# Coefficients applied straight from PSUM in the last expert layer, and a norm's moments taken earlier in the first one

## The chip, the cores and the metric

The kernel runs on one core of a Trainium2 chip. The metric is the device time of one execution in microseconds (us), the median of several runs. A core has five engines that work side by side: TensorE multiplies matrices into PSUM, VectorE (DVE in the rows) does elementwise work and reductions, ScalarE (ACT) does activations with a scale and a bias, GpSimd (POOL) does elementwise work on SBUF alone, and SyncE (SP) issues DMAs. Each runs its own instruction list in order, and they wait for one another on semaphores.

## The reference, cut to what matters

A residual stream x of 8 sequences x 512 tokens x 128 channels passes through four layers. Each layer is `x = x + layernorm(layer(layernorm(x)))`:

1. blocked attention, 2. a mixture of 8 SwiGLU experts (top 2) and a shared expert, 3. an RWKV block, 4. a mixture of 15 ReLU experts (top 3) and a shared expert.

The change touches layers 2 and 4. Layer 4 is

```
shared = relu(xt @ sW1 + sb1) @ sW2 + sb2
probs  = softmax(xt @ router_W + router_b); top_p, top_i = top_k(probs, 3)
cw     = zeros(n, 15); cw[n, top_i] = top_p
h      = relu(einsum('nd,edh->neh', xt, eW1) + eb1)
routed = einsum('ned,ne->nd', einsum('neh,ehd->ned', h, eW2) + eb2, cw)
out    = shared + routed
```

All 15 experts are computed for all tokens. An expert's coefficient is zero where it was not chosen and is never negative, so that `relu(z + b) * c` equals `relu((z + b) * c)`.

## The kernel before, in words

**Shapes.** Work goes sequence by sequence: b = 0 to 7, 512 tokens each. Products are held as 128 hidden channels x 512 tokens, one PSUM bank each. To keep float32 accuracy, each operand is split into a high part (rounded to the matmul's format) and a low part (the rest), and one product is three matmuls: high x high, high x low, low x high.

**Layer 4, `relu_experts_layer` (stage of about 661 to 914 us).** For each sequence there are 16 steps i: the shared expert (i = 0) and 15 experts. A step passes through these hands:

- TensorE, `first_product_of` (lines L861 to L863): three matmuls of W1 into one of two PSUM banks (`hidden_bank`).
- ScalarE, `relu` (L1366): `hidden = relu(bank + b1)`, from PSUM to SBUF.
- VectorE, `weigh` (L1490): `weighed = hidden * coefs`, two SBUF inputs; left out for i = 0.
- ScalarE, `take_high` (L1378): `weighed_high`, the high part.
- `take_low` (L1311): `weighed_low = weighed - weighed_high`; even steps on VectorE, odd ones on GpSimd.
- TensorE, `second_product` (L1435): three matmuls of W2, added up over the steps in `sum_bank`. TensorE does it four steps after the first product (LAG = 4).

`hidden` and `weighed` have four slots, `weighed_high` and `weighed_low` eight. Between the steps stands other work of the sequence. VectorE: the moments of the next-but-one sequence at i = 1 (`r.take_moments`), the router of the next one at i = 2, 4, 5, 6 (`shift`, `divide`, `take_top`, `split_coefs`), the moments of the previous one's output at i = 8 (`out_moments`, L42 to L50) and its normalization at i = 11 (`out_apply`, L63). GpSimd: `split_x` at i = 3, the powers of two norms (`take_power`, L91, L94, L56) at i = 5 and 7, and the addition to x at i = 11 (`add`, L1334). ScalarE: `copy_sum` (L1382), the transposed x, the exponents, and the next-but-one sequence's normalization at i = 12 to 15. SyncE stores the coefficients (`keep`) and spreads them to all partitions with three DMAs a sequence (`spread`, L1248), into four slots of five experts.

**Layer 2, `swiglu_experts_layer` (about 290 to 445 us).** Five steps a sequence. TensorE makes a gate and an up product; ScalarE takes `tanh` (L1054); VectorE makes two `scalar_tensor_tensor` (L1161, L1171), each with one input in PSUM and one in SBUF; GpSimd multiplies by the coefficient (L1013); TensorE's `down` (L1124) adds up. At the end of a sequence, VectorE takes the moments of the previous output and then those of x for sequence b + 2; GpSimd takes both powers; ScalarE, after `tanh` of step 4, does `normalize(b + 2)` and then `out_apply(b - 1)`, and only then `tanh` of step 0 of the next sequence.

The order of each engine is that of the code; nothing reorders it.

`Norm` normalizes with one VectorE instruction per tile of 128 tokens (subtract, multiply). `NormOnAct`, which the other norms use, has VectorE take one more small value (minus the mean), GpSimd one more small product (shift = minus mean x rstd), and ScalarE apply scale and bias.

## Time and profile before

| | |
|---|---|
| Time, three runs | 923.37, 924.31 (median), 926.42 us |
| The profiled execution | 924.5 us, span 922.8 us (first to last instruction) |
| TensorE's mean granted clock | 0.908 of full |
| Busy: PE, DVE, ACT, POOL | 715.8, 696.6, 499.4, 470.3 us |

Span and own time of the profiled execution differ by 1.7 us. Busy times are sums over four layers with different limits, so they say little on one of them. In a row of the groups, the time after the bar is the busy sum and the mean of one instruction, then the idle time of its engine just ahead of it and who ended that. Durations of instructions that follow each other overlap by some 0.08 us on VectorE and more on TensorE, so a sum of durations is a little over the busy time.

### The profile page before, as it was taken

Reading aid. Unit: us, or ns where it says so; the run is one execution under the profiler, and the core shown is the slowest. Engines: PE = TensorE matmul, PEld = TensorE weight load, DVE = VectorE, ACT = ScalarE, POOL = GpSimd, SP = SyncE. Lnnn points to the kernel's source line nnn. Section 1 sums busy time; section 2 is a strip of 40 time slices with the busy share of each in tenths; the row PEclk is TensorE's granted clock in tenths of the full one; section 3 lists DMA queues with packets and bytes.
Section 4 is the critical chain, followed back from the end, with each engine's and each line's share of the span. In section 5 each row is a group of like instructions: output and inputs, shape, how many; then the busy total and the mean of one; then the engine's idle time right before and its main releaser. Section 6 shows DMA issues by size and latency. Waiting matters only on the chain. (4 is left out here: it accounts for less than half of the span.)

```text
span 922.8 us, 16422 instructions
## 1 busy us (share of the span) xinstructions
PE 715.8 (78%) x5728; PEld 522.5 (57%) x5728; DVE 696.6 (75%) x1818; ACT 499.4 (54%) x971; POOL 470.3 (51%) x479
## 2 busy tenths in 40 slices
PE   3487898988854877888468888896589888988892
PEld 1265666766643765666235555555467666666671
DVE  5565887787744877678479889887388889888992
ACT  4343555554434433434436666663667776777671
POOL 7433565555453655446344444454445455545552
PEclk9688999999986999899779888896799999999996
DMA  5414332223050112111000000000422443144313
GB/s 144 91 33 92 73 68 53 52 49 71 5 132 24 71 48 70 69 47 47 0 1 1 1 1 0 1 1 0 156 83 112 167 173 121 58 168 173 130 44 91
DMA packets 40530, 62.75 MB, mean 68 GB/s; under 512 B 7864, under 2 KB 32072, under 8 KB 37376
## 3 DMA queue, kind: packets, MB, share of 16 engines
q1 hardware_dynamic: 40448, 61.71, 22.8%
q8 instruction: 45, 0.74, 0.3%
q14 instruction: 37, 0.30, 0.1%
HBM read 46.24 MB, written 2.47 MB: 53 GB/s over the span
## 5 line engine op out<-in xcount | busy, mean ns | idle before, releaser
L1490 DVE TENSOR_TENSOR re_weighed<-re_hidden,re_coefs 128x512 f32<-128x512 f32 x120 | 118.7, 994 | 30.5 <-ACT re_hidden L1366 29.8
L1311 POOL TENSOR_TENSOR re_weighed_low<-re_weighed,re_weighed_high 128x512 fp32r<-128x512 f32 x64 | 88.5, 1383 | 103.7 <-ACT re_weighed_high L1378 103.7
L264 POOL TENSOR_SCALAR_AFFINE_SELECT at_probs<-at_probs 128x512 f32<-128x512 f32 x128 | 81.3, 638 | 103.6 <-ACT at_probs L359 102.5
L579 DVE TENSOR_REDUCE at_neg_max<-bank 128x4 f32<-128x512 f32 x128 | 86.1, 686 | 55.1 <-PE bank L450 54.1
L359 ACT ACTIVATE at_probs<-bank 128x512 f32<-128x512 f32 x128 | 75.8, 595 | 92.7 <-PE bank L476 92.5
L1378 ACT ACTIVATE re_weighed_high<-re_weighed 128x512 fp32r<-128x512 f32 x120 | 75.5, 629 | 52.4 <-DVE re_weighed L1490 52.3
L1366 ACT ACTIVATE re_hidden<-bank,b 128x512 f32<-128x512 f32 x128 | 86.9, 679 | 12.9 <-PE bank L863 12.7
L861 PE MATMUL bank<-rer_x_high,high_w 128*128 128x512 f32 x128 | 57.8, 452 | 14.2 <-PEq L1725 8.8
L1435 PE MATMUL bank<-re_weighed_high,re_high_w 128*128 128x512 f32 x128 | 53.0, 414 | 19.6 <-DVE re_weighed_low L1311 18.8
L1013 POOL TENSOR_TENSOR sw_weighed<-sw_hidden,sw_coefs 128x512 f32<-128x512 f32 x32 | 41.0, 1282 | 51.8 <-DVE sw_hidden L1171 51.6
L445 PE MATMUL bank<-at_mask,ident_bf 128*128 128x512 bf16 x128 | 51.7, 404 | 11.3 <-DVE at_neg_max L579 7.7
L476 PE MATMUL bank<-at_q_rows,at_k_rows 128*128 128x128 bf16 x512 | 49.7, 222 | 7.0 <-DMA at_q_rows<-at_max_partsT 6.1
L450 PE MATMUL bank<-at_k_rows,at_q_rows 96*128 96x128 bf16 x512 | 52.9, 228 | 0.0
L450 PEld LDWEIGHTS bank<-at_k_rows,at_q_rows 96*128 96x128 bf16 x512 | 42.0, 102 | 17.2 <-issue 3.7
L1435 PE MATMUL bank<-re_weighed_high,re_low_w 128*128 128x512 f32 x128 | 51.6, 403 | 0.0
L863 PE MATMUL bank<-rer_x_low,high_w 128*128 128x512 f32 x128 | 51.5, 403 | 0.0
L1435 PE MATMUL bank<-re_weighed_low,re_high_w 128*128 128x512 f32 x128 | 51.4, 402 | 0.0
L862 PE MATMUL bank<-rer_x_high,low_w 128*128 128x512 f32 x128 | 51.2, 400 | 0.0
L1161 DVE SCALAR_TENSOR_TENSOR sw_gated<-sw_tanh_gate,bank 128x512 f32<-128x512 f32 x40 | 27.4, 684 | 28.7 <-ACT sw_tanh_gate L1054 28.4
L1311 DVE TENSOR_TENSOR re_weighed_low<-re_weighed,re_weighed_high 128x512 fp32r<-128x512 f32 x56 | 47.6, 850 | 0.7
L1054 ACT ACTIVATE sw_tanh_gate<-bank 128x512 f32<-128x512 f32 x40 | 23.8, 598 | 42.8 <-PE bank L863 42.8
L476 PEld LDWEIGHTS bank<-at_q_rows,at_k_rows 128*128 128x128 bf16 x512 | 32.8, 98 | 20.1 <-issue 10.0
(297 smaller groups left out, 2003.6 us busy)
## 6 DMA issues: line engine op xcount, KB each, us to landing
re_coefs<-rer_coefs_kept SPq DMA_DIRECT2D x24, 1280.0 KB, 9.1
sw_coefs<-swr_coefs_kept SPq DMA_DIRECT2D x64, 128.0 KB, 2.9
at_q_rows<-at_q SPq DMA_DIRECT2D x48, 128.0 KB
at_k_rows<-at_k SPq DMA_DIRECT2D x48, 128.0 KB
out<-x_tokens SPq DMA_DIRECT2D x1, 2048.0 KB, 8.7
w<-in_L_ffn_eW SPq DMA_DIRECT2D x2, 960.0 KB
at_q_rows<-at_max_partsT SPq DMA_DIRECT2D x48, 8.0 KB, 2.4
x_tokens<-in_L_attn_x SPq DMA_DIRECT2D x1, 256.0 KB, 2.7
```

What stands on the lines that cost most here:

```text
L264: pool.affine_select(out=slot, in_=slot, compare_op=ALU.is_ge, fill=0.0, base=0, pattern=[[0, GROUP], [1, P]], channel_multiplier=-1)\
L359: act.activation(probs[:, n % PROBS, :], key_bank[u % 2][:, :], ACT.Exp, scale=SCALE)\
L445: pe.matmul(bank[:, :], ident_bf[:, :], mask[:, :].rearrange("p (a k) -> p a k", a=1).to_broadcast([P, GROUP, P]), start=True, stop=False, ...
L450: mm = pe.matmul(tile_of(bank, j), q_rows[p][0:MAX_ROW, h, t * P:(t + 1) * P], k_rows[p][0:MAX_ROW, h, t * P:(t + 1) * P], start=False, st ...
L476: mm = pe.matmul(tile_of(key_bank[u % 2], j), k_rows[p][:, h, t * P:(t + 1) * P], q_rows[p][:, h, t * P:(t + 1) * P], start=True, stop=True)
L579: dve.tensor_reduce(neg_max[:, t, g * GROUP:(g + 1) * GROUP], score_bank[u % 2][:, :].rearrange("p (j k) -> p j k", k=P), AX.X, ALU.max, n ...
L861: pe.matmul(out, high, self.x_high[p][:, :], start=True, stop=False)
L1311: engine.tensor_tensor(weighed_low[:, s, :], source[:, i % HIDDEN, :], weighed_high[:, s, :].bitcast(FP32), ALU.subtract).then_inc(done, 1)
L1366: act.activation(hidden[:, i % HIDDEN, :], hidden_bank[i % 2][:, :], ACT.Relu, bias=w["b1"][:, i:i + 1]).then_inc(hidden_done, 1)
L1378: act.activation(weighed_high[:, i % PARTS, :], source[:, i % HIDDEN, :], ACT.Copy).then_inc(high_done, 1)
L1435: mm = pe.matmul(sum_bank[p][:, :], weight["w2"][:, i, :], h[:, s, :], start=False, stop=(i == STEPS - 1 and j == 2), skip_group_check=True)
L1490: dve.tensor_tensor(weighed[:, i % HIDDEN, :], hidden[:, i % HIDDEN, :], coef_slots[slot][:, (i - 1) % GROUP, :], ALU.mult).then_inc(weigh ...
```

## The change

In layer 2, VectorE takes the moments of sequence b + 2 after step 0 and no longer after step 3, and GpSimd takes their power between its first and second `weigh`.

In layer 4:

- `hidden` and ScalarE's `relu` are gone. VectorE's `weigh` reads the first product out of PSUM: `(bank + b1) * coefs`, one `scalar_tensor_tensor` with one PSUM and one SBUF input; for i = 0 a `tensor_scalar` adds the bias. It now stands ahead of `take_low` in its step.
- The relu comes later. For even steps, ScalarE's `take_high` is itself a Relu, and `take_low` on VectorE is `max(weighed, 0) - weighed_high`, a `scalar_tensor_tensor` with two SBUF inputs. For odd steps, ScalarE first clips `weighed` in place with a Relu, waits for that on a semaphore of its own (`clipped`), and then takes the high part; GpSimd's `take_low` is as before.
- The first products have four PSUM banks in place of two, and TensorE waits for `weigh` of four steps before.
- The output's norm is `NormOnAct`: `out_apply` goes from VectorE to ScalarE, at i = 11. GpSimd's `add` goes from i = 11 to i = 13.

Where the order moves: first GpSimd in layer 2, one sequence from its last `weigh` but one (`sw_weighed`) on. `swr_norm` is the norm of x for b + 2, `sw_norm_out` that of the previous output. Before:

```order
L1013 TENSOR_TENSOR sw_weighed<-sw_hidden,sw_coefs 128x512
L91 TENSOR_TENSOR sw_norm_out_rstd<-sw_norm_out_var_eps,minus_half 128x4
L94 TENSOR_TENSOR sw_norm_out_shift<-sw_norm_out_minus_mean,sw_norm_out_rstd 128x4
L91 TENSOR_TENSOR swr_norm_rstd<-swr_norm_var_eps,minus_half 128x4
L94 TENSOR_TENSOR swr_norm_shift<-swr_norm_minus_mean,swr_norm_rstd 128x4
L1013 TENSOR_TENSOR sw_weighed<-sw_hidden,sw_coefs 128x512
L1005 TENSOR_TENSOR x_tokens<-x_tokens,sw_yn 128x512
```

After, the same engine from a sequence's first `weigh` on:

```order
L1013 TENSOR_TENSOR sw_weighed<-sw_hidden,sw_coefs 128x512
L91 TENSOR_TENSOR swr_norm_rstd<-swr_norm_var_eps,minus_half 128x4
L94 TENSOR_TENSOR swr_norm_shift<-swr_norm_minus_mean,swr_norm_rstd 128x4
L1013 TENSOR_TENSOR sw_weighed<-sw_hidden,sw_coefs 128x512
L817 TENSOR_TENSOR swr_x_low<-swr_xnT,swr_x_high 128x512
L1013 TENSOR_TENSOR sw_weighed<-sw_hidden,sw_coefs 128x512
L91 TENSOR_TENSOR sw_norm_out_rstd<-sw_norm_out_var_eps,minus_half 128x4
L94 TENSOR_TENSOR sw_norm_out_shift<-sw_norm_out_minus_mean,sw_norm_out_rstd 128x4
L1013 TENSOR_TENSOR sw_weighed<-sw_hidden,sw_coefs 128x512
L1005 TENSOR_TENSOR x_tokens<-x_tokens,sw_yn 128x512
```

The pair for `swr_norm` has left the place behind `sw_norm_out`, where ScalarE waits for it, and stands between the first two `weigh`.

Second, VectorE in layer 4, from `take_low` of step 4 to step 11. `re_weighed` is `weigh`, `re_weighed_low` is `take_low`. Before:

```order
L1311 TENSOR_TENSOR re_weighed_low<-re_weighed,re_weighed_high 128x512
L1490 TENSOR_TENSOR re_weighed<-re_hidden,re_coefs 128x512
L892 TENSOR_TENSOR rer_coef<-rer_probs,rer_left 128x60
L1490 TENSOR_TENSOR re_weighed<-re_hidden,re_coefs 128x512
L1311 TENSOR_TENSOR re_weighed_low<-re_weighed,re_weighed_high 128x512
L1490 TENSOR_TENSOR re_weighed<-re_hidden,re_coefs 128x512
L42 BN_STATS re_norm_out_stats<-bank 128x6 x4
L48 BN_AGGR re_norm_out_moments<-re_norm_out_stats 128x2 x4
L50 TENSOR_SCALAR re_norm_out_var_eps<-re_norm_out_moments 128x4
L1490 TENSOR_TENSOR re_weighed<-re_hidden,re_coefs 128x512
L1311 TENSOR_TENSOR re_weighed_low<-re_weighed,re_weighed_high 128x512
L1490 TENSOR_TENSOR re_weighed<-re_hidden,re_coefs 128x512 x2
```

After:

```order
L1311 SCALAR_TENSOR_TENSOR re_weighed_low<-re_weighed,re_weighed_high 128x512
L892 TENSOR_TENSOR rer_coef<-rer_probs,rer_left 128x60
L1493 SCALAR_TENSOR_TENSOR re_weighed<-bank,b,re_coefs 128x512 x2
L1311 SCALAR_TENSOR_TENSOR re_weighed_low<-re_weighed,re_weighed_high 128x512
L42 BN_STATS re_norm_out_stats<-bank 128x6 x4
L48 BN_AGGR re_norm_out_moments<-re_norm_out_stats 128x2 x4
L50 TENSOR_SCALAR re_norm_out_var_eps<-re_norm_out_moments 128x4
L82 TENSOR_SCALAR re_norm_out_minus_mean<-re_norm_out_moments 128x4
L1493 SCALAR_TENSOR_TENSOR re_weighed<-bank,b,re_coefs 128x512 x2
L1311 SCALAR_TENSOR_TENSOR re_weighed_low<-re_weighed,re_weighed_high 128x512
L1493 SCALAR_TENSOR_TENSOR re_weighed<-bank,b,re_coefs 128x512 x2
L1311 SCALAR_TENSOR_TENSOR re_weighed_low<-re_weighed,re_weighed_high 128x512
```

`weigh` stands in pairs, the second one ahead of `take_low`; its input is the bank. One small instruction (minus the mean) is added, and the four `re_yn` of step 11, which followed the last row shown of before, are gone from this engine.

The diff, cut to its core:

```
@@ experts of layer 2: GpSimd
                     weigh(b, 1)
+                    if b + 2 < SEQS:
+                        r.norm.take_power(pool, b + 2)
                     weigh(b, 2)
...
                         norm_out.take_power(pool, b - 1)
-                    if b + 2 < SEQS:
-                        r.norm.take_power(pool, b + 2)
@@ VectorE
-                        if b + 2 < SEQS and i == 3:
+                        if b + 2 < SEQS and i == 0:
                             r.take_moments(dve, b + 2)
@@ experts of layer 4
-        hidden_bank, sum_bank, out_bank = banks[1:3], banks[5:7], banks[7]
+        hidden_bank, sum_bank, out_bank = banks[1:5], banks[5:7], banks[7]
-        norm_out = Norm(sb, sem, "norm_out", minus_half, x_loaded)
+        norm_out = NormOnAct(sb, sem, "norm_out", minus_half, x_loaded, yn_done)
@@ take_low
-            source = hidden if i == 0 else weighed
-            engine.tensor_tensor(weighed_low[:, s, :], source[:, i % HIDDEN, :], weighed_high[:, s, :].bitcast(FP32),
-                                 ALU.subtract).then_inc(done, 1)
+            if i % 2 == 0:
+                low = engine.scalar_tensor_tensor(out=weighed_low[:, s, :], in0=weighed[:, i % HIDDEN, :], scalar=0.0,
+                                                  in1=weighed_high[:, s, :].bitcast(FP32), op0=ALU.max,
+                                                  op1=ALU.subtract)
+            else:
+                low = engine.tensor_tensor(weighed_low[:, s, :], weighed[:, i % HIDDEN, :],
+                                           weighed_high[:, s, :].bitcast(FP32), ALU.subtract)
+            low.then_inc(done, 1)
@@ GpSimd
-                        if not first and i == 11:
+                        if not first and i == 13:
                             add(b - 1)
@@ ScalarE
-                def relu(b, i, first):
...
                 def take_high(b, i, first=False):
                     n = b * STEPS + i
+                    act.wait_ge(weighed_done, n + 1)
+                    if i % 2 == 1:
+                        act.activation(weighed[:, i % HIDDEN, :], weighed[:, i % HIDDEN, :], ACT.Relu)\
+                           .then_inc(clipped, 1)
+                        act.wait_ge(clipped, n // 2 + 1)
                     if not first or i >= PARTS:
                         act.wait_ge(summed, n + 1 - PARTS)
+                    act.activation(weighed_high[:, i % PARTS, :], weighed[:, i % HIDDEN, :], ACT.Relu).then_inc(high_done, 1)
...
+                        if not first and i == 11:
+                            out_apply(b - 1)
@@ TensorE
-                    if not first or i >= 2:
-                        pe.wait_ge(hidden_done, b * STEPS + i - 1)
+                    if not first or i >= HIDDEN:
+                        pe.wait_ge(weighed_done, b * STEPS + i + 1 - HIDDEN)
@@ VectorE
+                def weigh(b, i, first):
+                    n, slot = b * STEPS + i, (b * GROUPS + (i - 1) // GROUP) % SLOTS
+                    dve.wait_ge(first_product, n + 1)
+                    if not first or i >= HIDDEN:
+                        before = n - HIDDEN
+                        dve.wait_ge((low_even_done, low_odd_done)[i % 2], before // 2 + 1)
+                    u, z = weighed[:, i % HIDDEN, :], hidden_bank[i % HIDDEN][:, :]
+                    if i == 0:
+                        dve.tensor_scalar(u, z, w["b1"][:, 0:1], None, ALU.add).then_inc(weighed_done, 1)
+                        return
...
+                    dve.scalar_tensor_tensor(out=u, in0=z, scalar=w["b1"][:, i:i + 1],
+                                             in1=coef_slots[slot][:, (i - 1) % GROUP, :], op0=ALU.add, op1=ALU.mult)\
+                       .then_inc(weighed_done, 1)
@@ body
                     for i in range(STEPS):
+                        weigh(b, i, first)
                         if i >= 2 and i % 2 == 0:
                             take_low(dve, b, i - 2, first, low_even_done)
-                        if i >= 1:
-                            weigh(b, p, i, first)
...
-                        if not first and i == 11:
-                            out_apply(b - 1, second)
```

## Rows read from the trace of the kernel before

**Rows 1.** Layer 4 by stretch: us, busy PE, PEld, DVE, ACT, POOL; clock, DMA, GB/s.

```profile
661.60:702.65 41.05, 36.86 (x149) 27.89 (x150) 31.03 (x72) 29.95 (x52) 20.09 (x13) 0.89 0.45 161
...
733.09:763.77 30.68, 26.70 (x119) 20.05 (x119) 27.59 (x68) 22.41 (x43) 17.58 (x13) 1.00 0.35 130
856.00:883.50 27.50, 24.79 (x107) 18.81 (x107) 25.41 (x54) 19.80 (x36) 15.21 (x11) 1.00 0.38 144
883.50:906.60 23.10, 20.67 (x81) 14.74 (x79) 18.01 (x31) 14.45 (x26) 12.69 (x9) 0.93 0.00 1
```

**Rows 2.** Whom TensorE waited for, 661 to 907 us: total us, times, longest.

```profile
PE bank L1435 <- DVE re_weighed_low L1311: 18.8, 16, 2.7
PE bank L861 <- ACT re_hidden L1366: 5.4, 6, 1.0
```

**Rows 3.** Costliest groups of the page, layers 2 and 4.

```profile
L1490 DVE TENSOR_TENSOR re_weighed<-re_hidden,re_coefs 128x512 f32<-128x512 f32 x120 | 118.7, 994 | 30.5 <-ACT re_hidden L1366 29.8
L1311 POOL TENSOR_TENSOR re_weighed_low<-re_weighed,re_weighed_high 128x512 fp32r<-128x512 f32 x64 | 88.5, 1383 | 103.7 <-ACT re_weighed_high L1378 103.7
...
L1378 ACT ACTIVATE re_weighed_high<-re_weighed 128x512 fp32r<-128x512 f32 x120 | 75.5, 629 | 52.4 <-DVE re_weighed L1490 52.3
L1366 ACT ACTIVATE re_hidden<-bank,b 128x512 f32<-128x512 f32 x128 | 86.9, 679 | 12.9 <-PE bank L863 12.7
...
L1161 DVE SCALAR_TENSOR_TENSOR sw_gated<-sw_tanh_gate,bank 128x512 f32<-128x512 f32 x40 | 27.4, 684 | 28.7 <-ACT sw_tanh_gate L1054 28.4
...
L1311 DVE TENSOR_TENSOR re_weighed_low<-re_weighed,re_weighed_high 128x512 fp32r<-128x512 f32 x56 | 47.6, 850 | 0.7
```

**Rows 4.** Timeline of layer 4: start, duration, engine, line, operation.

```profile
744.44 2.39 DVE L1490 TENSOR_TENSOR re_weighed<-re_hidden,re_coefs 128x512 f32<-128x512 f32 x2
...
744.76 1.52 POOL L1311 TENSOR_TENSOR re_weighed_low<-re_weighed,re_weighed_high 128x512 fp32r<-128x512 f32 x1
...
748.03 1.37 DVE L1311 TENSOR_TENSOR re_weighed_low<-re_weighed,re_weighed_high 128x512 fp32r<-128x512 f32 x1
748.81 1.74 POOL L1334 TENSOR_TENSOR x_tokens<-x_tokens,re_yn 128x512 f32<-128x512 f32 x1
```

**Rows 5.** Groups by shape, VectorE first, then ScalarE.

```profile
L63 DVE TENSOR_SCALAR re_yn<-bank,re_norm_out_moments,re_norm_out_rstd 128x128 f32<-128x128 f32 x32 | 10.9, 398 | 1.2 <-POOL re_norm_out_rstd L56 1.2
L1972 DVE TENSOR_SCALAR rk_args<-rk_diff,rk_exp_decay 128x512 f32<-128x512 f32 x16 | 7.1, 483 | 0.3
L2024 DVE SCALAR_TENSOR_TENSOR rk_out<-rk_kv_gated,rk_x 128x512 f32<-128x512 f32 x8 | 6.1, 768 | 0.3
...
L100 ACT ACTIVATE sw_yn<-bank,sw_norm_out_shift,sw_norm_out_rstd 128x128 f32<-128x128 f32 x32 | 11.9, 449 | 10.0 <-POOL sw_norm_out_shift L94 10.0
```

**Rows 6.** Timeline around one sequence end in layer 2.

```profile
326.41 0.87 DVE L42 BATCH_NORM_STATS2 swr_norm_stats<-x_tokens 128x6 f32<-128x128 f32 x4
...
328.12 1.01 POOL L91 TENSOR_TENSOR swr_norm_rstd<-swr_norm_var_eps,minus_half 128x4 f32<-128x4 f32 x1 [0.24 <-DVE swr_norm_minus_mean L82]
...
329.20 0.20 POOL L94 TENSOR_TENSOR swr_norm_shift<-swr_norm_minus_mean,swr_norm_rstd 128x4 f32<-128x4 f32 x1
...
329.50 1.65 ACT L100 ACTIVATE swr_xn<-x_tokens,swr_norm_shift,swr_norm_rstd 128x128 f32<-128x128 f32 x4 [4.59 <-POOL swr_norm_shift L94]
...
331.05 1.48 ACT L100 ACTIVATE sw_yn<-bank,sw_norm_out_shift,sw_norm_out_rstd 128x128 f32<-128x128 f32 x4
...
332.43 0.59 ACT L1054 ACTIVATE sw_tanh_gate<-bank 128x512 f32<-128x512 f32 x1
...
333.05 0.69 DVE L1161 SCALAR_TENSOR_TENSOR sw_gated<-sw_tanh_gate,bank 128x512 f32<-128x512 f32 x1 [3.70 <-ACT sw_tanh_gate L1054]
```

**Rows 7.** Busy time by stretch, three sequences of layer 2, columns as in rows 1.

```profile
331.05:350.08 19.03, 14.75 (x87) 11.95 (x86) 14.05 (x50) 7.59 (x19) 10.06 (x10) 0.99 0.17 56
369.65:389.77 20.12, 16.07 (x87) 13.18 (x86) 13.81 (x50) 7.48 (x19) 10.09 (x10) 0.92 0.15 53
409.56:425.52 15.96, 14.00 (x85) 11.60 (x84) 12.82 (x42) 6.03 (x14) 7.66 (x8) 1.00 0.08 27
```

More of the change, by code:

```diff
@@ L1385, in body @@
                     for i in range(STEPS):
-                        relu(b, i, first)
                         if i >= 1:
@@ L1412, in first_product_of @@
                 def first_product_of(b, p, i, first):
[L1413 to L1414 removed]
+                    if not first or i >= HIDDEN:
+                        pe.wait_ge(weighed_done, b * STEPS + i + 1 - HIDDEN)
                     if i == 0:
                         pe.wait_ge(r.x_low_done, b + 1)
[L1417 removed]
+                    r.product(pe, b, p, hidden_bank[i % HIDDEN][:, :], high["w1"][:, i, :], low["w1"][:, i, :])\
                      .then_inc(first_product, 1)
```

38 lines of the change are left out of this document (7 added, 31 removed).

## The prediction

> **What bounds the kernel now.** I read the two layers that the change touches, each by the same four views: the page's groups, busy time by stretch, TensorE's waits, and a timeline of one sequence.
>
> Layer 4, by stretch [rows 1]. A full sequence in the middle takes 30.68 us, and in it TensorE is busy 26.70 and VectorE 27.59, at full clock. So neither is idle much, and TensorE's 4.0 us of idle time are what could be won. TensorE waits 18.8 us for VectorE's low part and 5.4 for ScalarE's relu over the stage [rows 2]. VectorE is slow because of GpSimd: `weigh`, a product of two SBUF tensors, takes 994 ns in the mean, and a `scalar_tensor_tensor` of the same 128x512 with one input in PSUM (L1161) 684, though GpSimd multiplies beside both [rows 3]. The timeline shows how: two `weigh` last 2.39 us while GpSimd takes a low part (1.52), and a low part on VectorE lasts 1.37 behind another one [rows 4]. VectorE and GpSimd hold each other up when both read SBUF.
>
> Layer 2. At a sequence's end ScalarE stands idle 4.59 us until GpSimd has the shift for sequence b + 2, then normalizes it (1.65), then the previous output (1.48), and `tanh` of the next sequence comes only at 332.43; VectorE idles 3.70 us for it [rows 6]. A sequence with this takes 19.03 to 20.12 us; the next to last has no b + 2 and takes 15.96 [rows 7].
>
> **Layer 4, part by part, for one sequence.**
>
> VectorE now: 15 `weigh` x 0.994 = 14.9, 8 low parts x 0.850 = 6.8 [rows 3], the four `re_yn` 10.9 / 8 = 1.4 [rows 5]; of the 27.6 that leaves 4.5 for the router and the moments. After: 16 first operations x 0.684 = 10.9 (the one of i = 0 is a `tensor_scalar` out of PSUM, which no row shows at this size; 483 ns from SBUF and 684 with two inputs bound it, I take the upper), 8 low parts unchanged, 4.5, and 0.1 for the value added. Sum 22.3. The low part is now a `scalar_tensor_tensor` with two SBUF inputs; one of those takes 768 ns beside GpSimd [rows 5] against 850 here, so I leave 850.
>
> The Trainium skill speaks against reading PSUM here: in "VectorE: DVE Perf Modes", section on the TRN2 errata, a VectorE instruction has a fixed part of 120 cycles with a PSUM source and 58 with an SBUF source. At 0.96 GHz that would be some 65 ns more for each of 120 `weigh`, an estimate of 7.7 us more VectorE work; even if all of it came to the end, the sum below would read 902. The 684 ns of L1161, with PSUM, do not show it.
>
> ScalarE: busy 22.4. It loses 16 relus, 86.9 / 8 = 10.9, and gets 8 clips x 0.63 (as L1378) = 5.0 and four `re_yn` 11.9 / 8 = 1.5 [rows 3, 5]; its wait for its own clip costs between nothing and a whole operation, 0.63; I take 0.1 each. Sum 18.8. GpSimd: 17.6 and one small product of 0.2 [rows 1, 6]. All are under TensorE's 26.7, which becomes the bound.
>
> The chain of a step gets shorter: relu 0.68 goes from every step, and in odd ones the clip 0.63 takes its place. From the end of a first product, an odd step needs 0.69 + 0.63 + 0.63 + 1.38 plus hops of some 0.1, about 3.7 us; its second product comes four steps of six matmuls later. A step is 26.7 / 16 = 1.67 us, so 5 to 6 us are there. It is hidden with about 2 us to spare, and four banks are not tight: TensorE waits for `weigh` of four steps before, done long ago.
>
> What is late next: VectorE's bunch at i = 1 to 8. Moments (about 1.5), shift, divide, `take_top` and the output's moments (about 1.6) stand between `weigh`s, 4.5 us of 16 steps' extras in 8 of them, and even low parts and the router's small products still meet GpSimd's low parts, `split_x` and powers of 1.3 to 1.7 us each [rows 4]. Working through one sequence with TensorE at its own pace, `take_top` ends some 14.3 us after the sequence's start, a `weigh` follows, and the low part of step 4 is done at 15.7, or 16.4 behind GpSimd, where TensorE wants it at about 14.7: a wait of 1 to 1.7 us. The later low parts come in time. I take 1.2 us of waits left of the 4.0: 27.9 us, 2.8 less. Both ends: none gained, all 4.0 gained.
>
> Sum for the layer: five full sequences x 2.8 = 14.0. The first stretch (41.05 us, TensorE 36.86) has 4.2 idle; I take 3.0. The next (27.50 and 24.79) has 2.7, I take 1.9; the last (23.10 and 20.67) 2.4, of which the final products' latency stays, I take 1.0 [rows 1]. Together 19.9. In the tail the output's norm stands bare: GpSimd's pair takes 329.40 - 328.12 = 1.28 in place of 1.01 [rows 6], ScalarE's tiles 0.05 each more than VectorE's [rows 5], so +0.4 or 0.5.
>
> **Layer 2.** The moments and powers for b + 2 are long done at the sequence's end. ScalarE can normalize in its idle 4.59 us, and the previous output as soon as its own shift is there, which is before 328.12. So 1.48 from about 328.0: `tanh` of the next sequence at about 329.4 in place of 332.4, 3.0 us earlier. Against this VectorE does the moments (from 326.41 until GpSimd is released at 328.1, some 1.5 on VectorE itself) [rows 6] between its two operations of step 0 and those of step 1, where it now runs without a gap up to the router: 1.5 come back. Net 1.5 to 1.6. A check by another way: the sequence without b + 2 takes 15.96 [rows 7]; with the moments' 1.5 that is 17.5, where the rows have 19.03 and 20.12, so 1.5 to 2.6. The 20.12 had a granted clock of 0.92: with less idle time at the sequence's end it may stay up, which the 19.03 at 0.99 puts at up to 1 us. GpSimd's power lies between `weigh` 1 and 2, where it idles for VectorE. Six sequences have the move; I take 1.9 x 5 and 1.5 for the first: 11.0. Ends: 0 and 3.0 x 6 = 18, 7 to 14 likely.
>
> **Sum.** The profiled execution took 924.5, its span 922.8; the median of the runs is 924.3, so no correction but 0.2. 924.5 - 19.9 - 11.0 + 0.4 = 894.0. I say 894.
>
> **The rivals.**
>
> 1. All waits of TensorE in layer 4 go: VectorE's 22.3 of 26.7 leave slack enough for the bunch. 4.0 x 5 + 4.2 + 2.7 + 1.5 = 28.4, with 11 to 14 in layer 2: 882 to 885. For it: the sum of the work. Against: work of one engine comes in order and bunched.
>
> 2. `weigh` still meets GpSimd, since its coefficients come from SBUF. Then VectorE has 16 x 0.994 + 6.8 + 4.6 = 27.3 and stays the bound; only the relu's 5.4 us of waits go: 924.5 - 5 - 11 = 908. Against: L1161's mean is 684.
>
> 3. Layer 2 gives nothing, as the moments only move and `tanh` ends up waiting for the output's norm or for TensorE: 924.5 - 20 = 905. Against: the 15.96 sequence.
>
> 4. Slower. GpSimd's low part of an odd step and VectorE's of the even one before start at almost the same time (VectorE's behind the first operation two steps on, GpSimd's behind clip and high part: 4.4 and 4.3 us after the even step begins, by the durations above), and if GpSimd is first each time, VectorE's low part lasts a whole GpSimd instruction more: up to 1.74 + 0.69 = 2.4 us. A pair of steps then has 1.2 + 2.4 = 3.6, eight of them 29, with 5.5 to 6.5 of the rest about 35.5, that is +5 a sequence: 924.5 + 38 - 11 = 951. It decides against the change from a mean low part of 2.0 us on; the longest in the rows is 1.37, and a late VectorE runs into the time when GpSimd is free again. The Trainium skill, "SBUF — State Buffer", section "Who interferes with whom", has the port pair as an exclusive lock, held for the whole instruction; the 1.37 agrees with a wait for part of one.
>
> 5. Both gains small, within 0.3% (some 2.8 us, about what a measurement of this kernel can tell from no change).
>
> **How the numbers follow.** The forecast 0.58, rival 1 0.15, rival 2 0.08, rival 3 0.12, rival 4 0.04, rival 5 0.03. Faster is the first four, 0.93; same 0.03, slower 0.04. The forecast's own range is 887 to 902. The range of 8 in 10 reaches over rivals 1 and 3: 882 to 906.
>
> **What would show it.** L1490's successor at 0.68 to 0.70 us in the mean: `weigh` is free of GpSimd; near 0.99 it is rival 2. The distance of `copy_sum` to `copy_sum` in the middle of layer 4: 27.9; 26.7 is rival 1, over 30 rival 2 or 4. The mean of VectorE's low parts: about 0.85; over 2.0 it is rival 4. TensorE's waits for that low part at steps 4 to 9. In layer 2, ScalarE's wait before `swr_xn` gone, `tanh` to `tanh` of a sequence 17.4 to 18, and the moments' 1.5 us directly ahead of step 1. The prediction is wrong if the other two layers move by more than a microsecond or two, or if the sum is right by a gain in one layer that makes up for the other.

## The result

The kernel after the change takes 886.9 us in the median of four runs (885.58 to 888.98), beside 924.8 for the kernel before on the same chip: a ratio of 0.959, 95% interval 0.956 to 0.962. The forecast was 894, its range of 8 in 10 from 882 to 906.

The profiled execution of after took 888.98 us, its span 887.3, so it is the slowest of its four runs. The table sets it beside the profiled execution of before (924.5), cut at the first of layer 4's first products and at the first and the last `copy_sum`.

| part | before | after | difference | forecast |
|---|---|---|---|---|
| start to layer 2's last sequence (its first `tanh`) | 426.91 | 417.96 | -8.95 | -11.0 |
| from there to layer 4's start (last sequence, RWKV layer) | 234.72 | 236.29 | +1.57 | 0 |
| layer 4's first stretch, to the first `copy_sum` | 41.02 | 38.03 | -2.99 | -3.0 |
| five full sequences | 153.32 | 131.54 | -21.78 | -14.0 |
| the next | 27.56 | 25.25 | -2.31 | -1.9 |
| the last | 23.05 | 21.54 | -1.51 | -1.0 |
| tail | 16.2 | 16.7 | +0.5 | +0.4 |

In this pair layer 4 gave 28.6 us, 8.7 more than forecast, and the part with layer 2 gave 2 less. Only the first of the two is clear of the spread between executions. The +1.57 is no effect of the change: over the fourteen profiled executions (before, after and the twelve kernels below) the same stretch took 231.7 to 236.4. The part ahead of it varies too: the first `tanh` of layer 2's last sequence stands at 426.9 in before and at 429.1, 429.5 and 429.8 in three kernels below with the same layer 2, and at 416.5 to 418.2 in after and six kernels with its layer 2. By the means of the two groups this part gave 11.4, and not 8.95.

The groups of layer 4 on the page of after, which answer to [rows 3] (line, engine, operation, tiles, count; busy time, mean ns; idle time before and what ended it):

```profile
L1315 POOL TENSOR_TENSOR re_weighed_low<-re_weighed,re_weighed_high 128x512 fp32r<-128x512 f32 x64 | 87.1, 1360 | 82.3 <-ACT re_weighed_high L1370 67.9
...
L1493 DVE SCALAR_TENSOR_TENSOR re_weighed<-bank,b,re_coefs 128x512 f32<-128x512 f32 x120 | 87.9, 745 | 16.7 <-PE bank L863 15.9
L1370 ACT ACTIVATE re_weighed_high<-re_weighed 128x512 fp32r<-128x512 f32 x128 | 77.7, 627 | 15.6 <-DVE re_weighed L1493 12.5
...
L1365 ACT ACTIVATE re_weighed<-re_weighed 128x512 f32<-128x512 f32 x64 | 40.3, 630 | 46.2 <-DVE re_weighed L1493 46.2
...
L1311 DVE SCALAR_TENSOR_TENSOR re_weighed_low<-re_weighed,re_weighed_high 128x512 fp32r<-128x512 f32 x64 | 60.1, 939 | 0.0
```

`weigh` went from a mean of 994 ns to 745, and the idle time ahead of it from 30.5 us to 16.7: it no longer waits for a relu. The low part went the other way, from 850 to 939. The line's own answer gives the spread of each, minimum, median and maximum in ns:

```profile
L1493 DVE SCALAR_TENSOR_TENSOR re_weighed<-bank,b,re_coefs x120: 734/745/753, 658.0 to 865.4; 128x512 f32<-128x512 f32 x120
```

and of the low part:

```profile
L1311 DVE SCALAR_TENSOR_TENSOR re_weighed_low<-re_weighed,re_weighed_high x64: 673/688/1778, 661.2 to 866.1; 128x512 fp32r<-128x512 f32 x64
```

Not one of 120 `weigh`s was held up; some of the low parts still were, by up to 1.1 us. The first has one tensor input in SBUF and one in PSUM, the second two in SBUF. The Trainium skill, "SBUF — State Buffer", section "Who interferes with whom", has this rule: a VectorE instruction with at most one SBUF input, outside the two-port modes, does not contend with GpSimd, one with two does. The trace agrees on both rows: 753 ns at most, and up to 1778.

Layer 4 by stretch in after (us; busy PE, PEld, DVE, ACT, POOL; clock, DMA, GB/s), to set beside [rows 1]:

```profile
654.25:692.28 38.03, 36.10 (x147) 28.37 (x148) 29.37 (x73) 24.16 (x41) 20.85 (x13) 0.88 0.44 174
...
718.95:745.46 26.51, 25.86 (x119) 20.25 (x119) 23.47 (x65) 19.17 (x39) 16.17 (x14) 1.00 0.38 150
...
823.82:849.07 25.25, 24.03 (x106) 18.80 (x106) 21.62 (x51) 17.06 (x33) 15.20 (x12) 1.00 0.43 157
```

TensorE's waits from 719 to 849 us (total, times, longest), to set beside [rows 2]:

```profile
PE bank L1434 <- DVE re_weighed_low L1311: 3.9, 5, 1.2
PE bank L1444 <- ACT re_sumT L1379: 0.5, 1, 0.5
```

The sequence takes 26.51 us. TensorE does the same 119 matmuls as in before at the same clock, and yet its busy time is 25.86, not 26.70: the forecast took the 26.70 as a floor. Of its 4.0 us of idle time 0.65 is left, a wait for a low part. In before TensorE stopped for VectorE's low part at two places of a full sequence, at the second product of step 4 (1.1 to 1.4 us) and that of step 10 (1.1), and once for the relu. In after only the stop at step 4 comes back in each of the sequences 1 to 6: 0.60, 0.65, 0.72, 0.71, 0.62 and 1.22 us.

In layer 2, the first `tanh`s of the sequences stand at 296.37, 312.13, 333.49, 350.46, 367.42, 384.39, 401.36 and 417.96. The distances are 15.76, **21.36**, 16.97 four times, and 16.60; in before they were 17.90, 18.64, 19.02, 19.57, 20.12, 19.79, 15.98. The first and the middle four are shorter by 2.0 to 3.2 us; the second became longer by 2.7. The last has no move in it: its 0.6 more are no effect of the change, as the kernels below that share its code read 15.95 to 16.60 there. The timeline of the second (start, duration, engine, line, operation):

```profile
312.15 0.28 DVE L1545 TENSOR_SCALAR share_wk<-rwkv_wk,mix_rest 128x128 f32<-128x128 f32 x1
312.30 4.54 POOL L924 TENSOR_TENSOR low_w<-w,high_w 128x2048 fp32r<-128x2048 f32 x1 [0.67 <-ACT high_w L917]
312.34 4.58 DVE L1545 TENSOR_SCALAR share_wv<-rwkv_wv,mix_rest 128x128 f32<-128x128 f32 x1
```

And the waits of that sequence, 312 to 334 us:

```profile
ACT sw_tanh_gate L1054 <- PE bank L863: 10.2, 3, 7.4
...
PE bank L861 <- DVE sw_weighed L1171: 3.6, 1, 3.6
```

An operation of 0.28 us took 4.58, as long as GpSimd's that had begun 0.04 us before it, and behind it in VectorE's list stood the pair L1161 and L1171, which makes the hidden values, so TensorE waited 3.6 and ScalarE 7.4 in one piece. Both operations prepare weights of later layers and neither was touched by the change. In before the four of this line (L1550 there) were through at 313.05, and GpSimd's began at 313.96; the sequence is now shorter, and they meet. TensorE's clock is not the cause: it fell to its lower level (1.2 GHz) for 3.4 us, but only behind the stop, and the distance is the same 21.3 to 21.4 in kernels below whose mean granted clock over it was 0.92, 0.90 and 0.84. The Trainium skill, "SBUF — State Buffer", section "Who interferes with whom", says of `tensor_scalar` that it can take both ports, and that whoever issues first then holds the shared pair for the whole instruction. The trace agrees: 4.54 and 4.58 us.

### The profile page after: what moved, and what is told of

Its sections match the earlier page's. It is cut to its first block and busy times, and to the rows that moved or that the text cites. A ratio compares the mean times of both kernels' runs of the same rounds, so it can differ in the third digit from the quotient of the medians.

```text
span 887.3 us, 16280 instructions
## 1 busy us (share of the span) xinstructions
PE 704.3 (79%) x5728; PEld 525.1 (59%) x5728; DVE 674.0 (76%) x1802; ACT 474.3 (53%) x939; POOL 464.0 (52%) x487
## 5 line engine op out<-in xcount | busy, mean ns | idle before, releaser
L1493 DVE SCALAR_TENSOR_TENSOR re_weighed<-bank,b,re_coefs 128x512 f32<-128x512 f32 x120 | 87.9, 745 | 16.7 <-PE bank L863 15.9
L1370 ACT ACTIVATE re_weighed_high<-re_weighed 128x512 fp32r<-128x512 f32 x128 | 77.7, 627 | 15.6 <-DVE re_weighed L1493 12.5
L1365 ACT ACTIVATE re_weighed<-re_weighed 128x512 f32<-128x512 f32 x64 | 40.3, 630 | 46.2 <-DVE re_weighed L1493 46.2
L445 PE MATMUL bank<-at_mask,ident_bf 128*128 128x512 bf16 x128 | 51.7, 404 | 11.4 <-DVE at_neg_max L579 7.8
L1311 DVE SCALAR_TENSOR_TENSOR re_weighed_low<-re_weighed,re_weighed_high 128x512 fp32r<-128x512 f32 x64 | 60.1, 939 | 0.0
L492 PE MATMUL bank<-at_probs,at_v_wide 128*32 128x128 f32 x1024 | 41.7, 281 | 1.9 <-POOL at_probs L264 1.9
```

The source lines that it names most:

```text
L1311: low = engine.scalar_tensor_tensor(out=weighed_low[:, s, :], in0=weighed[:, i % HIDDEN, :], scalar=0.0, in1=weighed_high[:, s, :].bitcast ...
L1370: act.activation(weighed_high[:, i % PARTS, :], weighed[:, i % HIDDEN, :], ACT.Relu).then_inc(high_done, 1)
L1493: dve.scalar_tensor_tensor(out=u, in0=z, scalar=w["b1"][:, i:i + 1], in1=coef_slots[slot][:, (i - 1) % GROUP, :], op0=ALU.add, op1=ALU.mult)\
```

## The experiments

The layer-4 periods repeat to 0.1 us between kernels whose layer 4 is the same, all but the last (23.05 in before at a granted clock of 0.93, 22.47 in `l2_only` at 1.00), though whole runs differ by several us (before, in these runs, from 921 to 932). So layer 4 is judged by the sum of its **seven periods**, first to last `copy_sum`: 203.93 in before and 178.33 in after. `copy_sum` is ScalarE's and does not fall on the same matmul each time, so a single period is less sure than the sum. Layer 2 is judged by its seven `tanh` distances, which repeat less well where it is as in before: their sum is 131.02 there and 133.0 to 133.2 in three kernels with the same layer 2; as in after it is 120.95 to 121.6. Whole times are medians, ratios against before on the same chip.

### Each half alone

`l4_only`: after, with layer 2's three edits undone.

```diff
...
-                        if b + 2 < SEQS and i == 0:
+                        if b + 2 < SEQS and i == 3:
                             r.take_moments(dve, b + 2)
```

> The change of the last layer alone; the first experts' norm stays where it was in the kernel before. Theory A (read from the trace of after): the last layer gives 28.7 us less and 0.5 more at the tail, so about 896.5 us, and copy_sum to copy_sum in the last layer stays near 26.5. Rival B (the forecast's own sum for this layer): 19.9 less and 0.4 more, 905; then part of the 28.7 would belong to a luckier clock or start. Layer 2's tanh intervals are those of before (17.9 to 20.1).

Measured: 898.4 us, ratio 0.968 (0.963 to 0.973), seven periods 178.29, the first stretch 38.02. Theory A holds: the 28.6 us of layer 4 are its own. The `tanh` distances were expected as in before and are not all: 17.90, 18.62, 21.05, 18.66, 20.02, 19.74, 17.06, in sum 2.0 more with the same code.

`l2_only`: before, with those three edits alone (the same lines the other way).

> The kernel before with only the first experts' norm moved to the beginning of the sequence. Theory A: layer 2 gives about 9 us (four middle intervals 10.6 less, the first 2.1 less, the second 2.7 more because GpSimd's low_w meets VectorE's share_wv), so about 915.5 us. Rival B (the forecast): 11 less, 913.7, with no interval longer than before. Rival C: nothing, 924.5. The last layer's period stays near 30.7.

Measured: 915.5 us, ratio 0.986 (0.981 to 0.991). The `tanh` distances are 15.76, 21.35, 16.98, 16.96, 16.97, 16.97, 15.96, the seven periods 203.25. Theory A: the collision comes with this edit, in whichever kernel. Its 915.5 us is met, but against before on the same chip (928.3) the gain is 12.7 us and not 9. By stretch the two halves are those of after. By whole times they give 29.8 and 12.7 us, together 42.5, beside 37.9 for both; the intervals leave room for that difference.

### Layer 2: the collision

`mix_later`: after, with VectorE's preparation for the RWKV layer, the split of its mixing weights (`share_wk`, `share_wv` and their neighbours), one sequence later.

```diff
                 for b in range(SEQS):
                     body(b, b % 2)
-                    if b == 0:
+                    if b == 1:
                         prepare_next(dve)
```

> The kernel after with VectorE's split of the next layer's mixing weights (share_wv and its neighbours) issued one sequence of layer 2 later. Theory A: the 4.58-us share_wv beside GpSimd's low_w is what makes the second tanh interval 21.4 instead of about 17.0; moved away, that interval is 17 and the kernel 4.3 us faster, 882.6. Rival B: GpSimd's low_w delays whatever short VectorE operation stands there, and the interval stays 19 to 21; the time stays within 1.5 us of 886.9.

Measured: 883.1 us, ratio 0.952 (0.947 to 0.956). The distances are 15.77, 18.14, 18.61, 16.96, 16.98, 16.96, 15.96. The second fell by 3.2, so the collision was the cause of most of the 4.4 that it had over 17.0; but the third rose by 1.6. The seven distances sum to 119.38, 2.2 less than in after, 0.6 of it the last one's; the rest of the 3.8 between the medians is not theirs. VectorE in this kernel where the split stands now:

```profile
328.81 0.15 DVE L1541 TENSOR_SCALAR mix_rest<-rwkv_mix_v 128x1 f32<-128x1 f32 x1
328.88 1.23 DVE L1542 TENSOR_SCALAR share_wv<-rwkv_wv,rwkv_mix_v 128x128 f32<-128x128 f32 x1
...
330.35 1.35 DVE L1542 TENSOR_SCALAR share_wr_ffn<-rwkv_wr_ffn,rwkv_ffn_mix_r 128x128 f32<-128x128 f32 x1
```

and GpSimd in the same stretch:

```profile
328.72 1.31 POOL L1013 TENSOR_TENSOR sw_weighed<-sw_hidden,sw_coefs 128x512 f32<-128x512 f32 x1
330.31 1.30 POOL L1005 TENSOR_TENSOR x_tokens<-x_tokens,sw_yn 128x512 f32<-128x512 f32 x1 [0.28 <-DMA sw_coefs<-swr_coefs_kept]
```

Each of the two lasts until 0.1 us after GpSimd's operation beside it ends (330.03, 331.61). Rival B is refuted, and theory A holds in part: 3.2 of its 4.3 us came off the distance, and some of that went into the next one, where the moved operations meet GpSimd again, at 1.3 us in place of 4.5. What keeps the second distance at 18.1 is not shown.

### Layer 4: banks, norm, relu

`two_banks`: after, with two product banks; TensorE's product i waits for `weigh` i - 2.

```diff
-        hidden_bank, sum_bank, out_bank = banks[1:5], banks[5:7], banks[7]
+        hidden_bank, sum_bank, out_bank = banks[1:3], banks[5:7], banks[7]
...
-                        pe.wait_ge(weighed_done, b * STEPS + i + 1 - HIDDEN)
+                        pe.wait_ge(weighed_done, b * STEPS + i - 1)
```

> The kernel after with two product banks in the last layer instead of four: TensorE's first product i waits for weigh i-2. Theory A (VectorE's queue, with its lows, moments and splits, is up to several operations behind TensorE): copy_sum to copy_sum goes from 26.5 to 28 or more, 10 us or more in all, 897 or more. Rival B: taking the relu out of the chain did it all, and the banks are worth under 0.5 us a sequence: 887 to 890.

Measured: 886.6 us, ratio 0.955 (0.949 to 0.960); seven periods 180.00, 1.7 more than after. Theory A is refuted, rival B holds: 0.24 us a sequence. The first stretch of layer 4 was 1.7 shorter here than in after (36.35 and 38.03), so that the whole times do not show it.

`four_banks`: before, with four banks and nothing else.

```diff
...
-        hidden_bank, sum_bank, out_bank = banks[1:3], banks[5:7], banks[7]
+        hidden_bank, sum_bank, out_bank = banks[1:5], banks[5:7], banks[7]
...
-                        pe.wait_ge(hidden_done, b * STEPS + i - 1)
+                        pe.wait_ge(hidden_done, b * STEPS + i - 3)
...
```

> The kernel before with four product banks in the last layer in place of two, and nothing else: relu stays a ScalarE operation out of PSUM ahead of weigh. Theory A: the banks alone give TensorE up to two more products of lead over the relu, 5.4 us of relu waits in the layer go, and since the low part's wait stays, the seven periods fall from 203.9 to between 198 and 203. Rival B: the bank wait was all, and they fall to 185 or less. Rival C: nothing (within 1 us), since the lead is used up at the low part's wait.

Measured: 927.3 us, ratio 1.000 (0.998 to 1.003); seven periods 203.43, and the 0.5 under before lies in the last period alone (22.46), where `l2_only` with two banks has it too. Rival C: the banks give nothing. These are TensorE's waits over the seven periods, in before (702 to 907 us):

```profile
PE bank L1435 <- DVE re_weighed_low L1311: 15.8, 14, 1.4
PE bank L861 <- ACT re_hidden L1366: 5.4, 6, 1.0
PE bank L848 <- ACT rer_xn L100: 2.0, 5, 0.4
```

and with four banks (706 to 910 us):

```profile
PE bank L1435 <- DVE re_weighed_low L1311: 16.3, 15, 1.4
PE bank L848 <- ACT rer_xn L100: 5.8, 5, 1.2
```

TensorE no longer waits for relu. Of the 5.4 us it loses 3.8 again at the transposes of a coming sequence's x (L848), which ScalarE normalizes, 0.5 at VectorE's low part and 0.4 at GpSimd's.

`banks_norm`: before, with four banks and the output norm on ScalarE (relu and `weigh` as before).

```diff
...
                         if not first and i == LAG:
                             copy_sum(b - 1, 1 - p)
+                        if not first and i == 11:
+                            out_apply(b - 1)
...
```

> The kernel before with two of the last layer's three edits: four product banks and the output norm on ScalarE; relu stays ScalarE's, and weigh still multiplies two tiles of SBUF. The seven periods were 203.9 before, 203.5 with four banks alone and 178.3 in after. Theory A (what frees the layer is that weigh reads PSUM and so neither waits for relu nor stands behind GpSimd's low): the norm alone gives at most 1.6 us a sequence (its VectorE time), and the seven periods lie between 192 and 203. Rival B (VectorE's time is what counts, whoever it is saved from): 192 or less.

Measured: 917.9 us, ratio 0.991 (0.988 to 0.994); seven periods 193.47, four of the five full sequences 28.92 each. With four banks, the norm by itself is worth 10.0 us of the last layer. That lies at the lower end of theory A's range and carries rival B's meaning: about 1.7 us a sequence, all that the four operations cost VectorE and a little more. The place shows in TensorE's waits: with four banks it waits 1.1 us at step 10 of each full sequence, at a low part that stands behind VectorE's `out_apply`, and here it never does; the 1.4 at step 4 stay as they were. A full sequence of this kernel:

```profile
734.71:763.63 28.92, 26.54 (x120) 20.08 (x119) 26.30 (x65) 23.52 (x46) 17.52 (x14) 1.00 0.38 138
```

`norm_dve`: after, with the output norm back on VectorE, so the relu's removal and the banks without the norm.

```diff
...
                         if not first and i == 8:
                             out_moments(b - 1)
+                        if not first and i == 11:
+                            out_apply(b - 1, second)
...
```

> The kernel after with the last layer's output norm applied by VectorE again (four operations behind step 11) instead of by ScalarE. Theory A: TensorE sets the end of the last layer and VectorE has room for four operations of about 0.25 us beside 22 to 23 busy in 26.5, so the period stays within 0.3 us of 26.5 and the sum of seven periods within 2 us of 178.3; the kernel within 2 us of after, but the tail a little shorter. Rival B: VectorE is nearly the bound (its lows of 1.4 to 1.8 us behind GpSimd), and each sequence grows by 0.6 us or more, 4 us or more in all.

Measured: 888.8 us, ratio 0.961 (0.956 to 0.966); seven periods 181.81, 3.5 more than after, 0.5 a sequence. Between the two theories: VectorE has some room, but not for all of it. The stop at step 10 is back, at 0.3 to 0.4 us in the full sequences.

Taken together, from 203.4 (banks alone): the norm first gives 10.0 and the new `weigh` then 15.1; the new `weigh` first gives 21.6 and the norm then 3.5. The two are not separate gains. Both take time from VectorE, and whichever comes second finds less to win. The new `weigh` is itself several things (no relu ahead of it, an input in PSUM, 745 ns in place of 994); no run takes them apart.

### Layer 4: what holds the sequence at 26.5

`weigh_imm`: after, with the scalar of `weigh` an immediate; the bias of the 15 experts is left out of the computation.

```diff
-                    dve.scalar_tensor_tensor(out=u, in0=z, scalar=w["b1"][:, i:i + 1],
+                    dve.scalar_tensor_tensor(out=u, in0=z, scalar=0.0,
```

> The kernel after with weigh's bias left out of the computation: its scalar is the immediate 0.0 in place of the pointer to b1. Theory A: the pointer is what makes weigh 745 ns and not 684; with the immediate it is 680 to 690, and 16 x 0.06 us = 1 us of VectorE in a sequence is freed, which shortens the period by nothing or up to 0.3 us because TensorE sets the end. Rival B: reading the product bank (PSUM) costs the 60 ns, and weigh stays 745. Rival C: the chain through VectorE sets the end, and each period is 0.6 to 1 us shorter, 5 us in all.

Measured: 882.6 us, ratio 0.953 (0.950 to 0.957); seven periods 176.74, 1.6 less than after. The line's own answer:

```profile
L1493 DVE SCALAR_TENSOR_TENSOR re_weighed<-bank,re_coefs x120: 669/680/693, 654.6 to 858.4; 128x512 f32<-128x512 f32 x120
```

Theory A: with the product bank read as before, `weigh` is 683 ns in the mean. The 62 ns are the pointer's (the per-partition scalar in SBUF), and PSUM costs nothing that shows (the low parts, SBUF alone and undisturbed, have a median of 688). The 0.23 us a sequence are of theory A's size too.

`low_first`: after, with the even low part ahead of `weigh`, as in the kernel before.

```diff
                     for i in range(STEPS):
-                        weigh(b, i, first)
                         if i >= 2 and i % 2 == 0:
                             take_low(dve, b, i - 2, first, low_even_done)
                         elif i == 0 and not first:
                             take_low(dve, b - 1, STEPS - 2, False, low_even_done)
+                        weigh(b, i, first)
```

> The kernel after with the even low part ahead of weigh in VectorE's queue, as in the kernel before. Theory A (the new order of the two is of no weight once the product has four banks): periods within 0.3 us of 26.5, the kernel within 2 us of after. Rival B: weigh is now behind a low of up to 1.8 us, its high part on ScalarE and the second product are late, and the periods grow by 0.5 to 1.5 us, 4 to 10 us in all. Rival C: TensorE's waits for the low part (0.7 us in a sequence) go, and periods are 0.3 to 0.7 us shorter.

Measured: 877.0 us, ratio 0.948 (0.944 to 0.952); seven periods 171.93, 6.4 less than after. Rival C's sign, and more than its size: 0.9 a period in the mean. The stop at step 4 is gone in sequences 2 to 6. The stretches from its second `copy_sum`:

```profile
712.50:738.03 25.53, 25.53 (x120) 20.25 (x119) 23.05 (x65) 19.44 (x38) 16.41 (x14) 1.00 0.42 156
738.03:763.51 25.48, 25.48 (x121) 20.49 (x120) 23.02 (x65) 19.45 (x38) 16.34 (x14) 1.00 0.43 157
788.75:813.99 25.24, 25.24 (x119) 20.29 (x118) 22.93 (x55) 19.44 (x39) 16.19 (x14) 1.00 0.43 158
```

TensorE is busy for the whole of each. So its floor for a full sequence is 25.2 to 25.5 us. Counted on TensorE itself, between its transposes of the coefficients (L898), four such sequences take 25.3 to 25.5 here and 26.2 to 27.0 in after. (One period of after, from 798.71 to 823.82, reads 25.11 with a stop in it: the two `copy_sum`s at its ends fall on different matmuls, and only 115 lie between them.) The same matmuls read 26.70 in before and 25.86 in after, because busy time rises with the number of stops. This is TensorE in after around the stop:

```profile
723.17 0.40 PE L862 MATMUL bank<-rer_x_high,low_w 128*128 128x512 f32 x1
723.40 0.40 PE L863 MATMUL bank<-rer_x_low,high_w 128*128 128x512 f32 x1
724.45 0.50 PE L1434 MATMUL bank<-re_weighed_high,re_high_w 128*128 128x512 f32 x1 [0.65 <-DVE re_weighed_low L1311]
724.79 0.39 PE L1434 MATMUL bank<-re_weighed_high,re_low_w 128*128 128x512 f32 x1
725.02 0.39 PE L1434 MATMUL bank<-re_weighed_low,re_high_w 128*128 128x512 f32 x1
```

In flow they start 0.23 us apart and overlap, each 0.39 to 0.40 long. Over the stop the starts are 1.05 apart, and 0.34 to the next. So one stop costs 0.82 + 0.11 = 0.93 us, of which the waits show 0.65. VectorE at that place in after:

```profile
722.39 0.74 DVE L1493 SCALAR_TENSOR_TENSOR re_weighed<-bank,b,re_coefs 128x512 f32<-128x512 f32 x1
723.05 1.35 DVE L1311 SCALAR_TENSOR_TENSOR re_weighed_low<-re_weighed,re_weighed_high 128x512 fp32r<-128x512 f32 x1
```

and with the low first:

```profile
715.95 0.68 DVE L1311 SCALAR_TENSOR_TENSOR re_weighed_low<-re_weighed,re_weighed_high 128x512 fp32r<-128x512 f32 x1
716.55 0.74 DVE L1493 SCALAR_TENSOR_TENSOR re_weighed<-bank,b,re_coefs 128x512 f32<-128x512 f32 x1
```

GpSimd's low part beside it, in after:

```profile
722.55 1.30 POOL L1315 TENSOR_TENSOR re_weighed_low<-re_weighed,re_weighed_high 128x512 fp32r<-128x512 f32 x1 [0.89 <-ACT re_weighed_high L1370]
```

and with the low first:

```profile
716.11 1.67 POOL L1315 TENSOR_TENSOR re_weighed_low<-re_weighed,re_weighed_high 128x512 fp32r<-128x512 f32 x1 [0.90 <-ACT re_weighed_high L1370]
```

In after the low part stands behind a `weigh` that TensorE will want only steps later, and it comes 0.50 us after GpSimd's has begun, which holds it. Ahead of `weigh` it begins first: it takes 0.68, and GpSimd's, which has time, takes 1.67. Counted from the operation ahead of the pair, the low part ends after 724.40 - 722.39 = 2.01 us in after and after 0.68 here. In this pair the order wins twice, by one `weigh` and by who comes first. Over the whole layer only the first is left. The low parts are no shorter with the low first, as its page shows beside the 939 of after:

```profile
L1311 DVE SCALAR_TENSOR_TENSOR re_weighed_low<-re_weighed,re_weighed_high 128x512 fp32r<-128x512 f32 x64 | 60.1, 938 | 6.5 <-ACT re_weighed_high L1370 6.0
```

So the 6.4 us come from the place in the queue: the low part that TensorE wants next no longer stands behind a `weigh` that it wants later.

`low_two`: `low_first` with two banks in place of four.

> The kernel after with the even low part ahead of weigh and with two product banks in place of four. With the low first alone the seven periods were 171.9, with two banks alone 180.0 against 178.3. Theory A: the banks stay worth little, and the sum is 172 to 175. Rival B: once the low stands ahead of weigh, weigh is later and a two-bank lead is too short, so that the sum goes back to 178 or more.

Measured: 885.4 us, ratio 0.955 (0.951 to 0.958); seven periods 175.10, 3.2 more than with four banks. So the four banks are worth nothing in before, 1.7 in after and 3.2 here, where the sum is just beyond theory A's 172 to 175: in these three kernels the banks count for more, the less TensorE stops elsewhere.

### What both point to

`low_mix`: low first, and the split of the mixing weights in four parts of three operations, behind steps 1 to 4 of layer 2's sequence 2.

```diff
                         if b + 2 < SEQS and i == 0:
                             r.take_moments(dve, b + 2)
+                        if b == 2 and i > 0:
+                            prepare_next(dve, i - 1)
...
```

> Two edits of after: in the last layer the even low part ahead of weigh; in layer 2 the split of the mixing weights in four parts of three operations, behind steps 1 to 4 of sequence 2. Theory A: the two are independent: seven periods of 171.9 as with the low first alone, and layer 2's second interval 18.1 (GpSimd's low_w still stands there), the others 17.0 with the third at most 17.5; about 4 us less than with the low first alone (877.0), 873. Rival B: the short operations in sequence 2 each meet one of GpSimd's and the third or fourth interval is over 18.5, so that less than 2 us is gained.

Measured: 876.1 us, ratio 0.946 (0.943 to 0.949); seven periods 171.90; distances 15.78, 18.17, 17.91, 16.98, 16.97, 16.97, 16.60. The two edits are independent, and the second distance is as expected, but the third keeps 0.9 over 17.0 where at most 0.5 was expected. Of the 4 us that theory A expected over low first alone, 1.6 came by the sum of the distances (121.01 and 119.38; 2.2 without the last, whose 0.6 is spread) and 0.9 by the medians, which these runs cannot tell from nothing. That is rival B's size, but not its reason: no distance is over 18.5.

`low_mix4`: the same, and GpSimd's `low_w` in four pieces between the `weigh`s of sequence 1.

```diff
...
+                    if b == 1:
+                        prepare_pool(pool, 0)
                     weigh(b, 1)
+                    if b == 1:
+                        prepare_pool(pool, 1)
...
```

> As the kernel with low first and the mixing weights in four parts, and GpSimd's low_w (128x2048, 4.5 us) in four pieces of 1.1 us between the weighs of sequence 1 as well. Theory A: the 1.2 us that layer 2's second interval still has over 17.0 comes from GpSimd being 4.5 us in one piece, which delays its weighs; in pieces the interval is 17.0 to 17.5, and the kernel about 1 us faster than without. Rival B: GpSimd's sum of work in that sequence is what counts (10.0 + 4.5 in 17.0), and pieces change nothing (within 0.3 us).

Measured: 875.1 us, ratio 0.946 (0.943 to 0.949); second distance 17.71, 0.46 less, the others the same but the last. Neither theory: pieces give 0.46 where 0.7 to 1.2 was expected by the one and at most 0.3 by the other, and the whole kernel is not measurably faster than `low_mix`. Low first is the step that counts; either of the last two kernels is about 1.3% faster than after.

## Why the prediction was right, and where it missed

The time, 886.9, lies in the range of 882 to 906, 7 us below the forecast and just under its own range of 887 to 902. The largest term was off by 8.7 us, and the range was wide enough for it. Of the two things that the prediction said would make it wrong, one came at most in part: in the profiled pair the errors of the layers point in opposite directions, 8.7 more from layer 4 and 2.0 less from layer 2, but the 2.0 lies within the spread of the executions (by the means of four and seven kernels layer 2 gave 11.4, where 11.0 was forecast). Point by point:

- **TensorE's idle time is what can be won.** Right as a direction; the floor was mis-sized. "All are under TensorE's 26.7, which becomes the bound": the floor is 25.2 to 25.5. Taking busy time as a floor was the step that failed, and the largest. With 25.4 for it and the forecast's own 1.2 of waits the period would have been 26.6, near what was measured (26.51; 26.3 in the mean of the five full sequences).
- **Waits left, 1.2 us, at the low part behind `take_top`.** The place was right to the step: the low part of step 4, behind `take_top`, a `weigh` and GpSimd, in each of the sequences 1 to 6. The wait shown is 0.65, under the forecast's 1 to 1.7; with the restart about 1 us stands between 26.51 and the floor. Rival 1, all waits gone at 26.7, has the period nearly right for a wrong reason: not all waits went.
- **`weigh` at 0.684.** Free of GpSimd, as said; 745 was measured. The 61 ns are the pointer scalar's, which L1161 does not have. They cost 0.23 us a sequence. The Trainium skill, "VectorE: DVE Perf Modes", section on the TRN2 errata, which the prediction weighed, would put about the same 65 ns, an estimate from its cycles, to PSUM; the kernel with an immediate reads PSUM as well and has 683, so the measurement decides against that here.
- **Low parts unchanged at 0.850.** 939 was measured. Undisturbed they take 688 as in before, so more of them meet GpSimd (24 of 64 are over 0.9 us, 14 in before). Why they meet more often is open; it is not the swap with `weigh`, as `low_first` has 938. The prediction listed what the new code executes but did not ask what the swap of those two lines does to TensorE's wait; the swap costs 6.4 us, all of it hidden under a gain of 28.6. With the two terms above, VectorE was busy 23.47 in the sequence and not 22.3.
- **First stretch, next, last, tail** (-3.0, -1.9, -1.0, +0.4): -2.99, -2.31, -1.51, +0.5. That the first is met so well is in part luck: it took 38.0 in the three kernels with after's layer 4 (granted clock 0.88), and 36.1 to 36.4 in `two_banks`, `norm_dve` and `weigh_imm` (0.92 to 0.93), none of which has less work there for TensorE. That would be -4.7 to -5.0; what sets the one or the other is open.
- **Layer 2's gain, 1.9 a sequence.** The middle four gave 2.05, 2.60, 3.15 and 2.82, the first 2.14. The mechanism was right: these four now stand at 16.97, under the 17.4 to 18 that the prediction named. VectorE's moments were put at 1.5; 16.97 beside the 15.95 to 16.60 of the last distance, which has none, leaves them 1.0 at most. The clock did not stay up, as the prediction thought it might: it was 0.90 in these four, 0.92 to 0.96 in the same ones of before. It cost nothing, as `mix_later` has 16.96 to 16.98 at 1.00. Missed altogether was the second distance, +2.7 in place of -1.9, 4.6 us on one place: two preparations for other layers that the shorter sequence brought together. The runs that moved one of the two got back 1.6 to 2.2 of them.
- **Rivals 2 to 5.** 2 falls with 745 ns, 3 with `l2_only` (ratio 0.986) and 5 with the ratio of 0.959. Rival 4, GpSimd first each time, is the collision that does happen, in some low parts and in `share_wv`, but not each time: the mean is 0.94, far from its 2.0.

## What to carry to other kernels

An engine's busy time is no floor where it stops often; take the distance from start to start of its instructions in an undisturbed stretch, and count a stop as more than its wait. When a change makes a stretch shorter, list the long SBUF operations of GpSimd and the `tensor_scalar`s and two-input operations of VectorE near it, in the queues of work that the change does not touch as well, and ask which of them now overlap. Of two operations in one queue, the one whose consumer is nearest goes first: here that order was worth 6.4 us, a sixth of the whole change. And look at which step of a sequence an engine stops: the same stop in every sequence names the work that stands ahead of it.

## What the hardware showed that was not expected

- A per-partition pointer as the scalar of a `scalar_tensor_tensor` of 128x512 costs 62 ns: 745 with, 683 without, PSUM input in both.
- A `tensor_scalar` of 128x128 in SBUF, 0.28 us by itself, took 4.58, 1.35 and 1.23 beside GpSimd operations of 4.54, 1.30 and 1.31, each time until 0.1 us after that one's end.
- In two pairs of low parts, who began first paid less: VectorE's low part 0.68 and GpSimd's 1.67 when VectorE was 0.16 us ahead, 1.35 and 1.30 when GpSimd was 0.50 ahead.
- A stop of TensorE with a wait of 0.65 us moved its later starts by 0.93, at full granted clock (1.00, the level of 2.4 GHz) throughout.
